# Transposed attention scores as pairs of 64-row products in two banks, with the masks and maxima added first and a new TensorE order

## The chip, the cores and the metric

The kernel runs on one Trainium2 chip, as one program on its 8 cores (two dies of four). Each core takes 8 of the 64 batch entries and all the weights; the cores do not exchange data. The metric is the device time in microseconds of the slowest core.

## What is computed

A gated cross-attention block and a gated mixture-of-experts block, in float32. The part of the reference around which the change lies, cut:

```
att = einsum('bhqd,bhkd->bhqk', qp, kp) * (1.0 / sqrt(hd))      # 16 heads of 16, 256 queries, 120 keys
att = where(causal & mask, att, -1e9)
att = softmax(att, axis=-1)
y   = einsum('bhqk,bhkd->bhqd', att, vp)                         # then y @ Wo + bo
x   = x + tanh(g_xattn[0]) * y
x   = x + tanh(g_ffn[0]) * moe(layernorm(x))                     # router, top 2 of 16 experts, capacity 32
```

The queries come from `layernorm(x)`, keys and values from the context; all three projections have a bias. The router's softmax, the choice of two experts, the dispatch into slots and the experts' gated products follow.

## The kernel before, in words

All engines run lists written out by hand, each in its order; semaphores named in `Steps` tie them together (`upto(name, b)` is the count after step `name` of entry `b`). The 8 entries pass through a software pipeline: `step(b)` on every engine holds work of entry b-1 (after the softmax), of entry b (maxima, scores, values) and of entry b+1 (projections). After step 7 come the experts' stages, which the change doesn't touch.

Queries, keys and their low halves are kept as "hi" and "lo" parts in float32r, so a head of 16 becomes a contraction of `QK = 64` rows. `qT[:, u, :]` holds two heads (2u in rows 0 to 63, 2u+1 in rows 64 to 127) for 256 queries. `kbd[:, h, :]` holds the keys of head h in the 64 rows of that head; its other 64 rows are zero.

For entry b TensorE forms the scores twice. `maxima(b, units)` (unit u: 128 queries, 4 heads) puts the mask with one bf16 product of 512 columns and the scores with two products of 256 columns into a bank `ps_max`; VectorE reduces each bank to row maxima (L700, `maxima` there) into `shiftq`. `shifts` turns these and the mask's rows with four transposes (L1164), ScalarE copies them to `shiftT` (L485). `scores(b, units)` then forms the transposed scores (120 keys x 256 queries, two heads to a bank, four banks in turn: ps_score0, ps_score1, ps_max0, ps_max1): for each head one product of `kbd` with `qT` over all 128 rows (L1180) and one of `shift` with `shiftT` that adds mask and maximum (L1181). ScalarE's `exps` (L490) takes the exponential of a bank into `pT`, and `values` (L1194) multiplies by the values.

Around that, in `step(b)` on TensorE: `project_q(b+1, 0)` and `(b+1, 1)` (L1108, six products each, the second one releases step `q`), `attend(b-1)` (L1217, the output projection), `turn_normed(b-1)` (L1225, four transposes of the second layernorm's result `xn2`), `logits(b-1)` (L1233), `turn_k` (L1121), `values` and `turn_q` (L1133). VectorE's list in a step, after the last maxima, is: `split_k(b+1)`, `residual(b-1)` with the moments (L771, L658, L663; waits for `attend`), `bias_q(b+1)` (L732; waits for step `q`), `rows(b+2)` (L690, L692), `norm_again(b-1)` (L668; makes `xn2`), `split_q(b+1)` (L739, L747). `turn_normed(b-1)` waits for `xn2`.

## Time and profile before

| | us |
|---|---|
| median of 3 runs | 284.52 (282.08 to 286.0) |
| span of the profiled execution, slowest core | 283.4 |
| spans of the 8 cores | 267.4 to 283.4 |
| PE / DVE / ACT / POOL busy in it | 246.5 / 201.8 / 130.3 / 98.4 |

The record holds no device time of the profiled execution apart from its span; median and span lie 1.1 us apart. Busy times are sums over the span; matmuls overlap in the array, and so a busy PE says how long at least one was under way. The eight steps take the stretch from about 28 to 190 us of the span, the experts the rest.

### The profile page before, as it was taken

The page shows a single profiled execution, that of the slowest core. Times are in us where ns is not written, and L with a number is a line of the kernel's source. Part 1 is how long each engine was busy: PE and PEld are TensorE (multiplying, and loading weights), DVE is VectorE, ACT ScalarE, POOL GpSimd, SP SyncE. Part 2 cuts the span into 40 slices and gives each one's busy share as a digit, 9 for nine tenths or more (in the row PEclk, how much of TensorE's full clock was granted, in tenths as well). Part 3 has the DMA queues.
Part 4 walks back from the last instruction along what each step waited for, and adds up shares of the span by engine and source line. Part 5 has one row for each costly group of instructions (what it writes and reads, how often), then busy time and mean ns, then how long its engine had stood idle before and what let it go on. Part 6 is the DMA issues. An engine that isn't in the chain of part 4 may idle for free. (4 is left out here: it accounts for less than half of the span.)

```text
span 283.4 us, 5262 instructions; the slowest of 8 cores (267.4 to 283.4 us)
## 1 busy us (share of the span) xinstructions
PE 246.5 (87%) x2036; PEld 203.4 (72%) x2036; DVE 201.8 (71%) x474; ACT 130.3 (46%) x259; POOL 98.4 (35%) x145
## 2 busy tenths in 40 slices
PE   4755789989989989989989989899998993899942
PEld 1533577888888887887887887778896662896742
DVE  3165687897897997897899877754688870468534
ACT  2063239349359268278377275365243530133400
POOL 4077343043236136136136030000143178540550
PEclk9775899999999999999999999999999998699987
DMA  6799025940200200200200000000000564340844
GB/s 149 145 163 278 11 61 145 346 164 3 59 2 0 62 0 2 59 0 10 54 1 1 2 0 2 0 2 0 2 0 1 159 170 105 108 131 3 265 114 140
DMA packets 19255, 20.69 MB, mean 73 GB/s; under 512 B 4128, under 2 KB 16288, under 8 KB 19232
## 3 DMA queue, kind: packets, MB, share of 16 engines
q1 hardware_dynamic: 13408, 14.20, 17.8%
q0 software_dynamic: 1152, 3.15, 4.3%
q10 hardware_dynamic: 4672, 3.02, 4.0%
q8 instruction: 16, 0.26, 0.4%
q14 instruction: 7, 0.06, 0.1%
HBM read 15.12 MB, written 5.24 MB: 72 GB/s over the span
## 5 line engine op out<-in xcount | busy, mean ns | idle before, releaser
L700 DVE TENSOR_REDUCE shiftq<-ps_max 128x4 fp32r<-128x480 f32 x64 | 39.1, 650 | 16.2 <-PE ps_max L1155 16.1
L1155 PE MATMUL ps_max<-kbd,qT 128*128 128x256 f32 x128 | 34.6, 381 | 0.0
L1155 PEld LDWEIGHTS ps_max<-kbd,qT 128*128 128x128 f32 x128 | 25.5, 199 | 2.2 <-issue 0.3
L1151 PE MATMUL ps_max<-maskneg,bigident 128*128 128x512 bf16 x64 | 25.4, 396 | 1.5 <-DVE shiftq L700 1.5
L360 POOL TENSOR_TENSOR veps<-mv,epst 128x2 f32<-128x2 f32 x8 | 1.6, 194 | 67.6 <-DVE mv L663 67.6
L1133 PEld LDWEIGHTS ps_in<-ident_r,qcat 128*128 128x128 f32 x128 | 12.3, 145 | 11.6 <-issue 8.3
L490 ACT ACTIVATE work<-ps_score 120x512 f32<-120x512 f32 x32 | 17.5, 601 | 6.6 <-PE ps_score L1181 6.6
L1133 PE MATMUL ps_in<-ident_r,qcat 128*128 128x128 f32 x128 | 14.7, 262 | 4.8 <-ACT qT L503 3.2
L490 ACT ACTIVATE work<-ps_max 120x512 f32<-120x512 f32 x32 | 17.6, 615 | 0.0
L503 ACT CAST qT<-ps_in 128x512 fp32r<-128x512 f32 x32 | 17.3, 596 | 0.4 <-PE ps_in L1133 0.4
L1194 PE MATMUL ps_out<-work,vext 120*32 120x256 f32 x256 | 17.0, 385 | 0.0
L1321 PE MATMUL ps_out<-wp,hid 128*32 128x256 f32 x256 | 15.4, 383 | 1.8 <-DVE hid L906 1.8
L1180 PE MATMUL ps_score<-qT,kbd 128*120 128x256 f32 x64 | 16.1, 286 | 0.6 <-ACT shiftT L485 0.6
L1180 PE MATMUL ps_max<-qT,kbd 128*120 128x256 f32 x64 | 16.4, 290 | 0.0
L1181 PE MATMUL ps_max<-shiftT,shift 128*120 128x256 f32 x64 | 15.7, 280 | 0.0
L1181 PE MATMUL ps_score<-shiftT,shift 128*120 128x256 f32 x64 | 15.6, 279 | 0.0
L473 ACT CAST kcat<-kf 120x512 fp32r<-120x512 f32 x8 | 5.0, 619 | 22.4 <-DVE kf L716 17.5
L1217 PE MATMUL ps_out<-wo,yT 128*128 128x256 f32 x64 | 15.1, 379 | 0.0
L485 ACT CAST shiftT<-ps_max 128x256 fp32r<-128x256 f32 x16 | 5.2, 376 | 21.2 <-PE ps_max L1164 21.2
L747 DVE SCALAR_TENSOR_TENSOR qcat<-rows_qy,qscale,qcat 128x256 fp32r<-128x256 f32 x32 | 13.9, 492 | 0.4 <-ACT qcat L478 0.4
L1291 PE MATMUL ps_score<-work,wg 128*128 128x128 f32 x64 | 11.2, 296 | 3.2 <-issue 3.2
L1291 PEld LDWEIGHTS ps_score<-work,wg 128*128 128x128 f32 x64 | 9.6, 207 | 5.3 <-issue 5.2
(190 smaller groups left out, 674.0 us busy)
## 6 DMA issues: line engine op xcount, KB each, us to landing
wp<-in_L_ffn_w_proj SPq DMA_DIRECT2D x1, 2048.0 KB, 18.3
xin<-in_x ACTq DMA_DIRECT2D x6, 256.0 KB, 2.8
outputs<-staged SPq DMA_DIRECT2D x3, 512.0 KB
outputs<-yu SPq DMA_DIRECT2D x3, 512.0 KB
out<-x SPq DMA_DIRECT2D x6, 256.0 KB
cin<-in_ctx ACTq DMA_DIRECT2D x6, 120.0 KB, 2.9
xin<-in_x SPq DMA_DIRECT2D x2, 256.0 KB, 6.2
out<-x ACTq DMA_DIRECT2D x2, 256.0 KB
```

Of the source, the lines that this page charges most:

```text
L490: nc.scalar.activation(pT[0:S2, 2 * u:2 * u + 2, :], score_banks[u % 4][0:S2, :] .rearrange("p (h t) -> p h t", h=2), ACT.Exp).then_inc(ac ...
L503: nc.scalar.copy(qT[:, 4 * f:4 * f + 4, t * P:(t + 1) * P], ps["in"][f][:, :].rearrange("p (g t) -> p g t", g=4)).then_inc(act_a.sem, 1)
L700: V.tensor_reduce(shiftq[:, s, t, quad // 2, 4 * (quad % 2):4 * (quad % 2) + 4], ps["max"][u % 2][:, :].rearrange("p (h k) -> p h k", h=4) ...
L1133: ins = tr(ps["in"][f][:, g * P:(g + 1) * P].bitcast(F32R), flat(qcat[:, t])[:, (4 * f + g) * P:(4 * f + g + 1) * P], ident_r[:, :])
L1151: mm(bank[:, :].rearrange("p (h k) -> p h k", h=4), bigident[:, :], maskneg[:, s, t, :].unsqueeze(1).broadcast_to([P, 4, SP2]), start=True ...
L1155: ins = mm(bank[:, p * 2 * SP2:(p + 1) * 2 * SP2], qT[:, g, t * P:(t + 1) * P], kbd[:, HP * g:HP * (g + 1), :].rearrange("p h k -> p (h k) ...
L1180: mm(dst, kbd[:, h, 0:S2], qT[:, u, :], start=True, stop=False)
L1181: ins = mm(dst, shift[:, h % MH, :], shiftT[:, h // MH, :], start=False, stop=True)
L1194: ins = mm(bank[32 * j:32 * (j + 1), (g % 2) * T:(g % 2 + 1) * T], vext[:, b % 2, 4 * g + j, :], pT[0:S2, 4 * g + j, :], start=True, stop= ...
L1217: ins = mm(ps["out"][1][:, t * C:(t + 1) * C], yT[:, c, t * P:(t + 1) * P], wo[:, c, :], start=c == 0, stop=c == CC - 1)
L1291: ins = mm(hidden_banks[u % 4][:, (2 * p + m) * P:(2 * p + m + 1) * P], w[:, 2 * u + p, c, :], xe[:, c, 2 * u + p, :], start=c == 0, stop= ...
L1321: ins = mm(ps["out"][f][j * CAP:(j + 1) * CAP, (q % 2) * C:(q % 2 + 1) * C], hid[:, e, b * CAP:(b + 1) * CAP], wp[:, e, :], start=True, st ...
```

## The change

Each half of the scores (four units, eight heads) is now a call `scores(b, half)`. First come the eight `shift` products of its four banks; of the two of a bank, the first has `start` set and the second writes the other half of the bank without it. Then come the eight score products, each over the 64 rows of its head alone, in pairs: one of rows 0 to 63 into one bank and one of rows 64 to 127 into the next, so that the heads of a pair lie in two banks. The assignment of heads to banks changes for that (`head_of`), and `exps` writes each bank to two heads of `pT` that are two apart. In TensorE's step `maxima(b, (6, 7))` moves ahead of `project_q(b+1, 0)`, `shifts(b)` ahead of `attend(b-1)`, and `project_q(b+1, 1)` behind the first half of the scores; `turn_normed(b-1)` stands ahead of the second half, which is four units and was two. ScalarE's third and fourth exponentials move ahead of `split_q(b+1)`. VectorE's and GpSimd's lists are unchanged.

```
@@ exps
-                    nc.scalar.activation(pT[0:S2, 2 * u:2 * u + 2, :], score_banks[u % 4][0:S2, :]
+                    nc.scalar.activation(pT[0:S2, head_of(u, 0):head_of(u, 1) + 1:2, :], score_banks[u % 4][0:S2, :]
@@ step on ScalarE
                 if cur:
                     shifts(b)
-                    exps(b, range(2))
+                    exps(b, range(4))
                 if nxt:
                     split_q(b + 1)
-                if cur:
-                    exps(b, range(2, 4))
@@ on TensorE;   head_of = lambda u, p: 4 * (u // 2) + 2 * p + u % 2
-            def scores(b, units):
+            def scores(b, half):
+                units = range(4 * half, 4 * half + 4)
                 for u in units:
-                    bank = score_banks[u % 4]
                     if u >= 4:
                         pe.wait_ge(act_s.sem, act_s.upto(f"e{u - 4}", b))
...
                     for p in range(2):
-                        h = 2 * u + p
-                        dst = bank[0:S2, p * T:(p + 1) * T]
-                        mm(dst, kbd[:, h, 0:S2], qT[:, u, :], start=True, stop=False)
-                        ins = mm(dst, shift[:, h % MH, :], shiftT[:, h // MH, :], start=False, stop=True)
-                    ins.then_inc(pe_s.sem, 1)
+                        h = head_of(u, p)
+                        mm(score_banks[u % 4][0:S2, p * T:(p + 1) * T], shift[:, h % MH, :], shiftT[:, h // MH, :],
+                           start=p == 0, stop=False, skip_group_check=True)
+                for v in units[::2]:
+                    for p in range(2):
+                        for u in (v, v + 1):
+                            h = head_of(u, p)
+                            rows = slice(QK * (h % HP), QK * (h % HP + 1))
+                            ins = mm(score_banks[u % 4][0:S2, p * T:(p + 1) * T], kbd[rows, h, 0:S2], qT[rows, h // HP, :],
+                                     start=False, stop=True, skip_group_check=True)
+                            if p == 1:
+                                ins.then_inc(pe_s.sem, 1)
```

How the lists of the engines stand, in step 1 (steps 2 to 6 read the same). TensorE from the maxima to the output projection; L1108 is `project_q(b+1, 0)`, L1151 and L1155 are the maxima's units 6 and 7, L1217 is `attend(b-1)`, L1164 `shifts(b)`. Before:

```order
L1108 MATMUL ps_in<-wq,xnT 128x256 [waits dve_a]
L1108 MATMUL ps_in<-wq,xnT 128x256 x5
L1151 MATMUL ps_max<-maskneg,bigident 128x512 [waits dve_b,dve_k,gps_r]
L1155 MATMUL ps_max<-kbd,qT 128x256 x2
L1151 MATMUL ps_max<-maskneg,bigident 128x512 [waits dve_b]
L1155 MATMUL ps_max<-kbd,qT 128x256 x2
L1217 MATMUL ps_out<-wo,yT 128x256 [waits act_d]
L1217 MATMUL ps_out<-wo,yT 128x256 x3
L1164 MATMUL ps_max<-ident_r,shiftq 128x128 [waits dve_b]
L1164 MATMUL ps_max<-ident_r,shiftq 128x128
L1164 MATMUL ps_max<-ident_r,shiftq 128x128 [waits dve_b]
L1164 MATMUL ps_max<-ident_r,shiftq 128x128
```

The same place after (lines there stand 1 lower up to L1163 and 6 higher from `attend` on):

```order
L1150 MATMUL ps_max<-maskneg,bigident 128x512 [waits dve_b,dve_k,gps_r]
L1154 MATMUL ps_max<-kbd,qT 128x256 x2
L1150 MATMUL ps_max<-maskneg,bigident 128x512 [waits dve_b]
L1154 MATMUL ps_max<-kbd,qT 128x256 x2
L1107 MATMUL ps_in<-wq,xnT 128x256 [waits dve_a]
L1107 MATMUL ps_in<-wq,xnT 128x256 x5
L1163 MATMUL ps_max<-ident_r,shiftq 128x128 [waits dve_b]
L1163 MATMUL ps_max<-ident_r,shiftq 128x128
L1163 MATMUL ps_max<-ident_r,shiftq 128x128 [waits dve_b]
L1163 MATMUL ps_max<-ident_r,shiftq 128x128
L1223 MATMUL ps_out<-wo,yT 128x256 [waits act_d]
L1223 MATMUL ps_out<-wo,yT 128x256 x3
```

The first query projection and the maxima have changed places, and so have the turned maxima and the output projection.

TensorE around `turn_normed(b-1)` (L1225), before; the second query projection stands 24 score products ahead of it:

```order
L1180 MATMUL ps_score<-qT,kbd 120x256 [waits act_s]
L1181 MATMUL ps_score<-shiftT,shift 120x256
L1180 MATMUL ps_score<-qT,kbd 120x256
L1181 MATMUL ps_score<-shiftT,shift 120x256
L1225 MATMUL ps_out<-ident,xn 128x128 [waits dve_d]
L1225 MATMUL ps_out<-ident,xn 128x128 x3
L1180 MATMUL ps_max<-qT,kbd 120x256 [waits act_s]
```

After, from the first half's pairs (L1185) through the second query projection (L1107) and `turn_normed` (L1231) to the second half:

```order
L1185 MATMUL ps_score<-qT,kbd 120x256 x4
L1185 MATMUL ps_max<-qT,kbd 120x256 x4
L1107 MATMUL ps_in<-wq,xnT 128x256 [waits dve_a]
L1107 MATMUL ps_in<-wq,xnT 128x256 x5
L1231 MATMUL ps_out<-ident,xn 128x128 [waits dve_d]
L1231 MATMUL ps_out<-ident,xn 128x128 x3
L1178 MATMUL ps_score<-shiftT,shift 120x256 [waits act_s]
```

The second query projection now stands right ahead of `turn_normed`, with nothing in between.

ScalarE in the same step, before; L478 is `split_q(b+1)`, L517 the copy of the turned `xn2`:

```order
L485 CAST shiftT<-ps_max 128x256 [waits pe_b] x2
L490 ACTIVATE work<-ps_score 120x512 [waits pe_s] x2
L478 ACTIVATE qcat<-rows_qy,qscale 128x32x16 [waits dve_a]
L490 ACTIVATE work<-ps_max 120x512 [waits pe_s] x2
L517 COPY yT<-ps_out 128x512 [waits pe_d]
```

After:

```order
L486 CAST shiftT<-ps_max 128x256 [waits pe_b] x2
L491 ACTIVATE work<-ps_score 120x2x256 [waits pe_s] x2
L491 ACTIVATE work<-ps_max 120x2x256 [waits pe_s] x2
L479 ACTIVATE qcat<-rows_qy,qscale 128x32x16 [waits dve_a]
L518 COPY yT<-ps_out 128x512 [waits pe_d]
```

`split_q` stands behind the fourth exponential.

## Rows read from the trace of the kernel before

**Rows 1.** Busy us (instructions) of PE, PEld, DVE, ACT, POOL; clock, DMA share, GB/s.

```profile
90.00:111.00 21.00, 20.25 (x176) 17.56 (x174) 17.81 (x42) 12.99 (x27) 8.28 (x14) 1.00 0.09 22
```

**Rows 2.** Timeline of PE in one step; start us, us, what, idle before.

```profile
90.15 0.39 PE L1151 MATMUL ps_max<-maskneg,bigident 128*128 128x512 bf16 x1
...
95.98 0.96 PE L1108 MATMUL ps_in<-wq,xnT 128*128 128x256 f32 x6
...
96.79 0.39 PE L1151 MATMUL ps_max<-maskneg,bigident 128*128 128x512 bf16 x1
...
97.72 1.89 PE L1217 MATMUL ps_out<-wo,yT 128*128 128x256 f32 x8
...
99.25 0.64 PE L1164 MATMUL ps_max<-ident_r,shiftq 128*128 128x128 f32 x4
...
99.73 0.96 PE L1108 MATMUL ps_in<-wq,xnT 128*128 128x256 f32 x6
...
100.53 0.32 PE L1180 MATMUL ps_score<-qT,kbd 128*120 128x256 f32 x1
...
103.15 0.28 PE L1180 MATMUL ps_score<-qT,kbd 128*120 128x256 f32 x1
103.26 0.28 PE L1181 MATMUL ps_score<-shiftT,shift 128*120 128x256 f32 x1
104.29 0.66 PE L1225 MATMUL ps_out<-ident,xn 128*128 128x128 f32 x4 [0.75 <-DVE xn L668]
104.70 0.36 PE L1180 MATMUL ps_max<-qT,kbd 128*120 128x256 f32 x1
...
105.71 0.97 PE L1233 MATMUL ps_out<-wr,yT 128*128 128x16 f32 x8
...
106.54 0.85 PE L1121 MATMUL ps_score<-ident_r,kcat 120*128 120x120 f32 x8
...
107.32 1.07 PE L1194 MATMUL ps_out<-work,vext 120*32 120x256 f32 x16
...
108.32 0.87 PE L1133 MATMUL ps_in<-ident_r,qcat 128*128 128x128 f32 x8
...
110.83 0.39 PE L1151 MATMUL ps_max<-maskneg,bigident 128*128 128x512 bf16 x1
```

**Rows 3.** Timeline of DVE in the same step.

```profile
95.80 1.21 DVE L700 TENSOR_REDUCE shiftq<-ps_max 128x4 fp32r<-128x480 f32 x2
...
97.45 1.22 DVE L700 TENSOR_REDUCE shiftq<-ps_max 128x4 fp32r<-128x480 f32 x2 [0.43 <-PE ps_max L1155]
...
99.64 0.75 DVE L771 SCALAR_TENSOR_TENSOR x<-ps_out,tg_x,xb 128x512 f32<-128x512 f32 x1 [0.38 <-PE ps_out L1217]
...
101.39 0.66 DVE L732 TENSOR_TENSOR rows_qy<-ps_in,bqb 128x512 f32<-128x512 f32 x1
...
102.62 1.61 DVE L668 TENSOR_SCALAR xn<-x,mv,rstd 128x256 f32<-128x256 f32 x2
```

**Rows 4.** Timeline of ACT, the first exponentials of that step.

```profile
101.24 1.09 ACT L490 ACTIVATE work<-ps_score 120x512 f32<-120x512 f32 x2 [0.82 <-PE ps_score L1181]
```

**Rows 5.** Timeline of PE in step 7, columns as in rows 2.

```profile
179.78 1.89 PE L1217 MATMUL ps_out<-wo,yT 128*128 128x256 f32 x8
...
185.47 0.66 PE L1225 MATMUL ps_out<-ident,xn 128*128 128x128 f32 x4
```

**Rows 6.** Busy time and granted clock in late stretches, columns as in rows 1.

```profile
235.00:245.00 10.00, 4.58 (x20) 3.85 (x20) 0.92 (x3) 1.46 (x3) 8.02 (x9) 0.72 0.30 83
...
270.30:273.50 3.20, 0.00 (x0) 0.00 (x0) 0.71 (x2) 0.59 (x1) 2.39 (x4) 1.00 0.42 111
273.60:276.80 3.20, 3.12 (x14) 3.06 (x15) 1.60 (x5) 0.00 (x0) 0.68 (x1) 0.50 0.51 156
```

**Rows 7.** Timeline of PE in step 0, two units of the maxima.

```profile
28.45 0.63 PE L1151 MATMUL ps_max<-maskneg,bigident 128*128 128x512 bf16 x1
...
29.32 0.65 PE L1151 MATMUL ps_max<-maskneg,bigident 128*128 128x512 bf16 x1
```

More of the change, by code:

```diff
@@ L187, in build @@
         hidden_banks = ps["score"] + ps["in"]
+        head_of = lambda u, p: 4 * (u // 2) + 2 * p + u % 2
         ident_in, wk_in, wv_in, wq_in, biases_in = (sem(n) for n in "ident_in wk_in wv_in wq_in biases_in".split())
@@ L1354, in step @@
                     pe.wait_ge(gps_c.sem, gps_c.upto("q_lo"))
+                maxima(b, (6, 7))
                 if nxt:
                     project_q(b + 1, 0)
-                maxima(b, (6, 7))
+                shifts(b)
                 if prev:
                     attend(b - 1)
-                shifts(b)
+                scores(b, 0)
                 if nxt:
                     project_q(b + 1, 1)
-                scores(b, range(6))
                 if prev:
                     turn_normed(b - 1)
-                scores(b, range(6, 8))
+                scores(b, 1)
                 if prev:
```

## The prediction

> **What bounds the kernel now.** The list of cores first: the slowest core's span is 283.4 us, and the median of the runs is 284.52, so I work against the span and add 1.1 at the end. Then busy time by stretch: in 21 us of the steady steps PE is busy 20.25 us, DVE 17.81, ACT 12.99, at a granted clock of 1.00, that is at the upper level of 2.4 GHz [rows 1]. Then PE's timeline through one step. The steps repeat: their period is 20.68 us (unit 0 of the maxima starts at 90.15 and, a step later, at 110.83). In it PE's list runs without a pause worth naming but one: the last product ahead of `turn_normed` starts at 103.26, a slot of 0.12 later PE is free at 103.38, and L1225 starts at 104.29 [rows 2]. PE waits there 0.91 us for `xn2`, which DVE finishes at 102.62 + 1.61 = 104.23 [rows 3]. So the kernel is bound by PE's list in order, with one stall of 0.9 us a step set by DVE's list. An edit is worth what it does to the sum of PE's slots, and to the time at which `xn2` is there compared with the time at which PE's list gets to it.
>
> **Part 1: the products themselves.** The 16 `shift` products and 16 score products of an entry keep their number. Before, each takes a slot of 0.116 us (103.15 to 103.26, [rows 2]); the 16 `shift` products keep it. The 16 score products become 8 pairs. The trace of before has no product over 64 rows, so I bound a pair. If the two run at once it is one slot, 0.116; if not, two, 0.23. Between lies the case in which the products overlap but the two weight loads follow one another. The nearest row for a load is the transposes L1121, which need a load each and stream only 120 columns: 8 of them take 0.78 us to the next group (106.54 to 107.32), of which I count 0.10 as the change of tiling that follows, so 0.085 each, 0.16 for two. I take 0.16, because that loads are not free is seen and that they would run side by side is not. Eight pairs at 0.16 are 1.28 us against 1.86: -0.58 per step; the ends are -0.93 and 0.
>
> The nearest rows for packing are `values`, products into 32 columns of the array each: 16 of them start every 0.05 us and are through in 1.0 us (107.32 to 108.32, [rows 2]), while one such float32 product in `attend` takes 0.19 (8 in 1.53, 97.72 to 99.25). Four at once do run at once here. The Trainium skill (TensorE: Matmul & The Clock Gate, "Measured speedup vs the span model") gives 3.07 times for four row tiles; at that efficiency a pair would cost, as an estimate, 0.15, and the sum would be the same within 0.1 us a step.
>
> Changing from whole-array products to 32-column ones and back costs slots. Into `values` it is the 0.10 just counted; out of it, it is what 1.00 leaves after 16 products at a quarter of an `attend` product each (0.19 by the slots, 0.24 by 1.89 over 8, so 0.77 to 0.94): 0.06 to 0.23, and I take 0.13. I take the same for 64-row products: 0.10 in and 0.13 out, twice per step, +0.46. The bounds are 0 and 0.16 for each of the four (a product's length of 0.28 less its slot of 0.12), so 0 to 0.64. The Trainium skill (TensorEngine Tiling, "Key Properties") says that changing the tiling mode drains the engine; the 0.10 and 0.13 agree with it, and by it the pairs pay four drains a step where the kernel before pays none at this place.
>
> So the products, which look like the point of the change, come to -0.58 + 0.46 = -0.1 us of PE time a step, between -0.9 and +0.6.
>
> **Part 2: the new order, followed through steps 1 to 5.** I carry the step of [rows 2] and [rows 3] with its clock times.
> - `maxima` 6 and 7 no longer have a projection of 0.81 us (95.98 to 96.79) ahead of them. Unit 6 needs the bank of unit 4, unit 7 that of unit 5. DVE reduces 4 and 5 from 95.80 to 97.01, the first done at about 96.40. So unit 6 starts at 96.45 (PE waits 0.47), unit 7 at 97.05, and PE is free at 97.51 (two units take 0.93, 96.79 to 97.72).
> - `project_q(b+1, 0)`, 0.81: to 98.32. DVE's last reduction needs unit 7, which is 0.20 earlier than before, and ends at 98.33 where it was 98.67. `shifts` starts at 98.37 and takes 0.48 (99.25 to 99.73): to 98.85.
> - `attend`, 1.53: 98.85 to 100.4. It starts 1.13 later than at 97.72, and so does `residual` on DVE: 100.77 for 99.64. ScalarE's copies of the shift rows (ahead of the exponentials) are hidden by it.
> - First half of the scores: 8 slots 0.93, in 0.10, four pairs 0.64, out 0.13: 100.4 to 102.2.
> - `project_q(b+1, 1)`: 102.2 to 103.0, its result at 102.2 + 0.96 + 0.04 = 103.2. Before, it started at 99.73, and DVE's `bias_q` never waited for it: it came at 101.39, when the residual's moments were through. Now the moments are through at 102.5 and DVE waits until 103.2.
> - From the start of `bias_q` to that of `turn_normed` DVE needs 104.29 - 101.39 = 2.90 us (`bias_q`, `rows`, and the 1.61 of `norm_again`; [rows 3]). That puts `turn_normed` at 106.1. PE has had nothing else since 103.0, because the second half of the scores is queued behind it.
>
> This is the step of the argument with most weight: the stall ahead of `turn_normed` grows from 0.9 to 3.1 us, and `turn_normed` starts 1.8 us later in the step than before. The 24 products that used to cover `bias_q` and `norm_again` now stand ahead of the projection and behind the stall.
>
> Behind `turn_normed`, before: 0.41, then 8 products to 105.71, then `logits`, `turn_k`, `values`, `turn_q` to 110.83, together 6.54. After: 16 products instead of 8, of which 8 as pairs: 0.93 + 0.10 + 0.64 + 0.13 = 1.80 for 0.93, +0.87. ACT can follow: its first exponential came 0.7 after the scores began and each takes 0.54 [rows 2, 4]. After the change the first of the second half is ready about 1.9 after `turn_normed` starts and the fourth is done at 4.1; `turn_k` wants the second bank free (3.0) and gets to it at 3.3. What ACT does later in the step (`turn_k`, `yu`, `qT`) ends about 7.7 after `turn_normed`, the last copy but one at about 7.3, and the next maxima come at 7.4. No wait is added there, but a slack of tenths is all there is.
>
> A step is thus 1.8 + 0.87, some 2.65 us longer. With pairs at 0.116 it is 2.3, with pairs at 0.23 it is 3.3; an `attend` of 1.7, half-way between its slots' 1.53 and its 1.89, adds 0.2: 2.3 to 3.5.
>
> **Part 3: the other steps.** Step 6 has no `rows(b+2)` (101.96 to 102.56 in the step above): 2.05. Step 7 has no projection and no `bias_q`: `shifts` waits for DVE's last reduction (about 0.9 behind unit 7's slot) and pushes `attend` by 1.45; `turn_normed` follows `attend` by the DVE chain of 185.47 - 179.78 = 5.7 us as before [rows 5] less a wait under 0.1, so +1.4, and +0.87 behind it: 2.25. Step 0 has no entry before it. There the second half waits for four exponentials: the first bank is ready 1.4 us after the scores start, the fourth exponential done at 3.6, then one bank's adds, the pairs and two changes, 4.7 where 32 slots were 3.7: 1.1 (0 to 1.5). Sum: 1.1 + 5 x 2.65 + 2.05 + 2.25 = 18.7 us; ends 1.0 + 11.5 + 1.7 + 1.8 = 16 and 1.5 + 17.5 + 2.9 + 3.0 = 25. ScalarE's reorder and the strided output of the exponentials I cost at nothing: the stall of PE covers both, and even 0.1 per exponential ends ahead of `turn_k`.
>
> **Part 4: the clock.** A pause of 0.9 us leaves the granted clock at 1.00 in every step [rows 1]. After 3.2 us and more without a product (270.3 to 273.5) it reads 0.50, the lower level of 1.2 GHz, for at least the next 3.2 us with PE busy all the time [rows 6]. And in 235 to 245, where PE is busy 4.58 of 10 us in short pieces, the mean is 0.72. The new pause of 3.1 us is nearest to the 3.2, so I expect the clock to fall after most of them. At 0.50 a unit of the maxima takes 0.87 (28.45 to 29.32, [rows 7]) against 0.46; over 3.4 us that loses 1.6 us, and since a part of the stretch will lie in the pause and a part on transposes, which lose less, I take 1.3. Seven steps have a pause of 2.3 us or more; with five falls +6.5 us (0 to 12).
>
> **Sum.** 283.4 + 18.7 + 6.5 = 308.6 of span, 309.7 of time.
>
> **The rivals.**
> 1. *The clock holds.* The pause is 3.1, not 3.2, and not all of it need count. Then 283.4 + 18.7 + 1.1 = 303.2. Against it: the nearest row that shows a pause of this size shows a fall.
> 2. *The two products don't run at once* (the change doesn't do what it says). 8 pairs at 0.23 for 0.16 add 0.6 a step, 5 in 8 steps, with the clock falling too: 309.7 + 5 = 315. For it: no 64-row product in the trace. Against it: four at a time do run in `values`.
> 3. *Not slower: the stall doesn't grow.* One mechanism: `xn2` is there when PE's list gets to `turn_normed`. Then the old 0.91 goes, the products give -0.1 to -0.5, and the earlier maxima cost 0.65: -0.4 to -0.8 a step, 283.4 - 8 x 0.6 + 1.1 = 280. The point from which it decides: the time from the end of the second projection to `xn2` would have to be under about 0.7 us for the step not to grow; the rows make it 2.9 and more, and DVE's list, in which `bias_q` stands ahead of `norm_again`, is unchanged. What is left for it is an error of mine in who waits for whom.
>
> **How the numbers follow.** Forecast as written (303 to 316): 0.58. Clock holds, 299 to 305: 0.20. No overlap, 312 to 321: 0.12. Not slower: 0.04. The rest, 0.06, are delays of half the size, around 292 to 298, if some of the chain runs beside PE in a way I don't see. The range of 8 in 10 must take in the first and most of the second: 299 to 318. A measurement here tells about 2% from no change, 5.7 us, so 279 to 290 counts as the same. Faster by over 2%: 0.02. Within: 0.05. Slower: 0.93.
>
> **What the profile after would show.** Right: the stall ahead of `turn_normed` (released by DVE's L668) at about 3 us in steps 1 to 5 and 2.5 in 6, DVE's `bias_q` released by PE's projection, the same unit of the maxima every 23.3 us at full clock, the clock at 0.50 for one stretch in most steps. A pair's slots in a sequence of four pairs show 0.12, 0.16 or 0.23. Wrong: steps of 21 us or less, `turn_normed` without a wait, or second-half scores that start ahead of it. If the steps are right and the total still under 303, the clock held.

## The result and the profile after

| | before | after |
|---|---|---|
| median of 4 runs each | 284.94 (282.08 to 286.0) | 317.56 (315.75 to 321.33) |
| ratio, 95% interval | | 1.1175 (1.0954 to 1.1396) |
| profiled execution: time, span of the slowest core | 283.4 span | 318.61, 316.7 span |

The change makes the kernel 11.8% slower. The forecast was 309.7, with a range of 299 to 318: the time lies at the upper edge of the range, 7.9 us above the forecast. In some executions of any kernel here, the one before too, several cores of a die stand at a lower granted clock than the others (0.81 for long stretches), so medians below are over all runs of a kernel, and the reasoning goes by steps at full clock.

The list of cores comes first; span and mean granted clock:

```profile
core 0: 290.9 us, clock 0.955
core 1: 308.2 us, clock 0.897
...
core 3: 309.2 us, clock 0.889
...
core 6: 316.7 us, clock 0.876
```

The cores differ by 26 us, and they differ in their clock. So the reading starts on core 0, in a step in which the clock held, and goes on to core 3, on which it fell in every step. On core 0 the first unit of the maxima starts at 65.73 and, a step later, at 88.67. The columns of the first fence are those of [rows 1]:

```profile
65.73:88.67 22.94, 20.10 (x173) 16.52 (x173) 17.19 (x42) 12.76 (x27) 7.90 (x13) 1.00 0.08 19
```

A step takes 22.94 us, 2.26 more than the 20.68 of before, while PE is busy about as long as in a step before. PE's timeline on core 0, the answer to [rows 2]:

```profile
72.17 0.38 PE L1150 MATMUL ps_max<-maskneg,bigident 128*128 128x512 bf16 x1 [0.36 <-DVE shiftq L699]
...
74.47 1.96 PE L1223 MATMUL ps_out<-wo,yT 128*128 128x256 f32 x8
76.08 0.83 PE L1178 MATMUL ps_score<-shiftT,shift 128*120 128x256 f32 x4
76.74 0.63 PE L1178 MATMUL ps_max<-shiftT,shift 128*120 128x256 f32 x4
77.30 0.49 PE L1185 MATMUL ps_score<-qT,kbd 64*120 64x256 f32 x4
77.63 0.39 PE L1185 MATMUL ps_max<-qT,kbd 64*120 64x256 f32 x4
77.95 0.97 PE L1107 MATMUL ps_in<-wq,xnT 128*128 128x256 f32 x6
81.28 0.66 PE L1231 MATMUL ps_out<-ident,xn 128*128 128x128 f32 x4 [2.36 <-DVE xn L667]
```

`turn_normed` (L1231) waits 2.36 us for `xn2`, where it waited 0.75 before. Below I give a pause from the start of PE's last product ahead of it to its own start, since that can be compared between kernels: 1.03 before, 2.63 after (2.43 in step 6, 2.47 in step 7). The same wait in DVE's and GpSimd's timelines, the answer to [rows 3]:

```profile
76.47 0.75 DVE L770 SCALAR_TENSOR_TENSOR x<-ps_out,tg_x,xb 128x512 f32<-128x512 f32 x1 [1.83 <-PE ps_out L1223]
...
78.97 0.69 DVE L731 TENSOR_TENSOR rows_qy<-ps_in,bqb 128x512 f32<-128x512 f32 x1 [0.67 <-PE ps_in L1107]
79.58 0.39 DVE L689 TENSOR_REDUCE anyk<-allow 128x2 f32<-128x240 f32 x1
80.00 0.59 DVE L691 TENSOR_SCALAR qscale<-anyk 128x2 f32<-128x2 f32 x1
80.50 0.72 DVE L667 TENSOR_SCALAR xn<-x,mv,rstd 128x256 f32<-128x256 f32 x2
```

```profile
79.30 1.26 POOL L355 TENSOR_TENSOR xb<-xin,bob 128x512 f32<-128x512 f32 x1
```

`bias_q` (L731) now waits for the query projection, as forecast. But `norm_again` (L667) takes 0.72 us where it took 1.61: GpSimd's sum (L355) is nearly through when it starts. Before, the two began together, `norm_again` at 102.62 [rows 3] and the sum at 102.47:

```profile
102.47 1.29 POOL L354 TENSOR_TENSOR xb<-xin,bob 128x512 f32<-128x512 f32 x1
```

Core 3 shows what the pause does to the clock. Busy time and granted clock around one step's end, and the PE rows that begin the last stretch:

```profile
86.90:97.10 10.20, 10.20 (x73) 7.32 (x71) 4.49 (x14) 5.44 (x10) 3.76 (x6) 0.50 0.00 0
97.20:114.20 17.00, 14.19 (x103) 12.01 (x100) 12.30 (x29) 7.58 (x15) 4.02 (x7) 1.00 0.10 26
114.30:124.50 10.20, 10.20 (x72) 7.21 (x70) 4.38 (x14) 5.44 (x10) 3.77 (x6) 0.50 0.01 2
```

```profile
113.62 0.66 PE L1231 MATMUL ps_out<-ident,xn 128*128 128x128 f32 x4 [2.34 <-DVE xn L667]
114.03 0.99 PE L1178 MATMUL ps_score<-shiftT,shift 128*120 128x256 f32 x4
...
115.81 0.78 PE L1185 MATMUL ps_score<-qT,kbd 64*120 64x256 f32 x4
116.39 0.63 PE L1185 MATMUL ps_max<-qT,kbd 64*120 64x256 f32 x4
```

The clock reads 1.00 up to 0.6 us after the end of the pause (113.62 to 114.20), then 0.50 (1.2 GHz) for 10.2 us, with PE busy in all of them. The first four of the 64-row products take 0.58 us to the next group (115.81 to 116.39), where on core 0 they take 0.33 (77.30 to 77.63). This comes back in each of core 3's steps 1 to 6, each of them 27.3 us long (27.1 the last).

Over all cores, 39 of the 48 steps 1 to 6 hold such a fall. 20 last 3.4 us, 2 last 6.8 and 17 last 10.2; the step grows by 1.3 (at times 1.5), 2.9 and 4.0 to 4.4 us. The slowest core before (core 1) and after (core 6), by where their time goes:

| us | before | after | of the list | of the clock |
|---|---|---|---|---|
| start to the maxima of entry 0 | 28.45 | 27.15 | | |
| step 0 | 20.34 | 20.47 | 0.1 | |
| steps 1 to 6 | 124.2 | 155.6 | 13.3 | 18.1 |
| step 7 to `turn_normed` | 12.49 | 13.92 | 1.4 | |
| to the first dispatch | 4.28 | 8.66 | 0.7 | 3.6 |
| dispatch, first expert | 43.7 | 44.8 | | 1.1 |
| the rest | 49.9 | 46.1 | | |

The middle rows add 38.4 us: 15.6 of longer lists and 22.8 of the clock. Start and rest give 5.1 back; they vary among cores in any kernel here (the rest is 38.6 to 55.8 us over the cores of before). Core 1 of before had a mean clock of 0.93 in its step 0, so this pair of cores shows less of step 0's longer list than cores at full clock do.

### The profile page after: what moved, and what is told of

Read it like the earlier page. It is cut to its first block and busy times, and to the rows that moved or that the text cites. A ratio compares the mean times of both kernels' runs of the same rounds, so it can differ in the third digit from the quotient of the medians.

```text
span 316.7 us, 5262 instructions; the slowest of 8 cores (290.9 to 316.7 us)
## 1 busy us (share of the span) xinstructions
PE 271.6 (86%) x2036; PEld 214.4 (68%) x2036; DVE 196.2 (62%) x474; ACT 132.1 (42%) x259; POOL 97.7 (31%) x145
## 5 line engine op out<-in xcount | busy, mean ns | idle before, releaser
L1200 PE MATMUL ps_out<-work,vext 120*32 120x256 f32 x256 | 23.8, 510 | 0.0
L1132 PEld LDWEIGHTS ps_in<-ident_r,qcat 128*128 128x128 f32 x128 | 13.9, 157 | 10.1 <-issue 8.2
L1231 PE MATMUL ps_out<-ident,xn 128*128 128x128 f32 x32 | 6.6, 342 | 16.3 <-DVE xn L667 16.3
L1132 PE MATMUL ps_in<-ident_r,qcat 128*128 128x128 f32 x128 | 16.3, 283 | 0.9 <-DVE qcat L746 0.6
L1327 PE MATMUL ps_out<-wp,hid 128*32 128x256 f32 x256 | 15.4, 383 | 1.8 <-DVE hid L905 1.8
L1231 PEld LDWEIGHTS ps_out<-ident,xn 128*128 128x128 f32 x32 | 4.2, 169 | 17.9 <-DVE xn L667 17.9
L1223 PE MATMUL ps_out<-wo,yT 128*128 128x256 f32 x64 | 15.6, 387 | 0.0
L770 DVE SCALAR_TENSOR_TENSOR x<-ps_out,tg_x,xb 128x512 f32<-128x512 f32 x8 | 6.0, 752 | 14.4 <-PE ps_out L1223 14.4
L1178 PE MATMUL ps_score<-shiftT,shift 128*120 128x256 f32 x64 | 13.9, 347 | 0.6 <-ACT shiftT L486 0.6
L509 ACT COPY yu<-ps_out 128x512 f32<-128x512 f32 x16 | 9.4, 588 | 12.0 <-PE ps_out L1200 11.6
L347 POOL TENSOR_TENSOR cT<-cin,cT 128x240 fp32r<-128x240 f32 x7 | 5.1, 725 | 28.8 <-ACT cT L465 28.8
L1150 PEld LDWEIGHTS ps_max<-maskneg,bigident 128*128 128x128 bf16 x64 | 6.1, 96 | 10.2 <-issue 5.0
```

What stands on the lines that cost most here:

```text
L1132: ins = tr(ps["in"][f][:, g * P:(g + 1) * P].bitcast(F32R), flat(qcat[:, t])[:, (4 * f + g) * P:(4 * f + g + 1) * P], ident_r[:, :])
L1150: mm(bank[:, :].rearrange("p (h k) -> p h k", h=4), bigident[:, :], maskneg[:, s, t, :].unsqueeze(1).broadcast_to([P, 4, SP2]), start=True ...
L1178: mm(score_banks[u % 4][0:S2, p * T:(p + 1) * T], shift[:, h % MH, :], shiftT[:, h // MH, :], start=p == 0, stop=False, skip_group_check=True)
L1200: ins = mm(bank[32 * j:32 * (j + 1), (g % 2) * T:(g % 2 + 1) * T], vext[:, b % 2, 4 * g + j, :], pT[0:S2, 4 * g + j, :], start=True, stop= ...
L1223: ins = mm(ps["out"][1][:, t * C:(t + 1) * C], yT[:, c, t * P:(t + 1) * P], wo[:, c, :], start=c == 0, stop=c == CC - 1)
L1327: ins = mm(ps["out"][f][j * CAP:(j + 1) * CAP, (q % 2) * C:(q % 2 + 1) * C], hid[:, e, b * CAP:(b + 1) * CAP], wp[:, e, :], start=True, st ...
```

## The experiments

The experiments ran in four sets; the median of the kernel before in them was 284.15, 286.05, 285.68 and 287.0. A "full-clock step" is a step among 1 to 5 without a fall. "Whole array" means score products over 128 rows as before, "pairs" the 64-row ones. Falls are counted in the profiled execution, steps 1 to 6 of all eight cores.

| kernel | products | full-clock step | pause | falls in 48 steps (over 3.4 us) | median us |
|---|---|---|---|---|---|
| before | whole array | 20.68 | 1.03 | 0 | 284 to 287 |
| after | pairs | 22.94 | 2.63 | 39 (19) | 317.56 |
| e1_fill | pairs | 22.95 | 0.35, filled | 0 | 304.3 |
| e2_order | whole array | 23.02 | 2.55 | 24 (0) | 310.75 |
| e5_whole | whole array | 23.03 | 2.54 | 27 (3) | 310.74 |
| e4_q_back | pairs | 22.75 | 2.63 | 34 (0) | 310.68 |
| e3_products | pairs | 21.50 | 2.21 | 29 (28) | 306.83 |
| e3_fill | pairs | 21.51 | 0.28, filled | 0 | 296.61 |
| e8_e3_whole | whole array | 21.60 | 1.94 | 1 | 293.73 |
| e7_tn_early | whole array | 21.60 | 1.94 | 5, all in step 1 | 291.89 |
| c3_tn_last | pairs | 21.63 | 0.47 | 0 | 294.62 |
| c1_bias_first | whole array | 20.05 | 0.39 | 2, both in step 1 | 282.83 |

**e1_fill: work in the pause, so that the clock holds.**

```
+                    fill(b, 11)     # 11 bf16 products of ones, 128x512, into a free bank, used by nothing
                     turn_normed(b - 1)
```

> The changed kernel with 11 bf16 products of 512 columns (all ones, into the free bank ps_in0) in PE's list ahead of turn_normed in steps 1 to 7; they fill some 2.4 us of the pause and their result is never read. Theory A (the pause lets the granted clock fall, and the fall is what the time has beyond the longer list): every step from 1 on takes 22.9 to 23.2 us on every core, the clock stays at 1.00 through the steps, and the time is 284.9 + 6 x 2.3 + 2 = 301 us, 298 to 304. Theory B (the falls cost little, the time is in the list itself or in slots that the trace does not show well): within 1% of the changed kernel, 314 to 320 us. Should the filling delay turn_normed, the steps show it as more than 23.2 us.

304.3 us (300.62 to 314.24), 13.3 less than the changed kernel, although only work was added. PE's timeline on core 0 shows the pause filled:

```profile
80.37 0.97 PE L1114 MATMUL ps_in<-wq,xnT 128*128 128x256 f32 x6
81.18 2.55 PE L1097 MATMUL ps_in<-ones 128*128 128x512 bf16 x11
83.70 0.66 PE L1238 MATMUL ps_out<-ident,xn 128*128 128x128 f32 x4
```

The stretch 60 to 150 us of core 3, in which the changed kernel has a granted clock of 0.78, now reads:

```profile
60.00:150.00 90.00, 88.09 (x709) 68.53 (x709) 66.74 (x164) 50.74 (x100) 30.30 (x51) 1.00 0.09 20
```

Steps 2 to 5 are 22.93 to 22.97 on all eight cores. So the clock part is shown: it is what the idle time ahead of `turn_normed` does to the rest of the step, and it is worth 13 us by the medians (22.8 on core 6 of the profiled execution). The slowest core of e1_fill's profiled execution has a span of 298.8, 15.4 above the 283.4 of before, and that is the longer list. The median is 20 us above that of before, and 3 above my 301; where the other 4 to 5 us lie is not shown.

**e2_order: the new order with the old products** (and the old banks, mask and maximum added after each product).

```
-                scores(b, 0)
+                scores(b, range(4))     # two products of 128 rows per head, in turn, as before
```

> The changed kernel's order on PE and ACT, with the products as before: each head over all 128 rows, followed by its shift product, no pairs, old heads per bank. Theory A (the order makes the loss, the pairs are worth 0.2 us a step): a pause of 2.2 to 2.6 us ahead of turn_normed, 23.0 to 23.3 us a step at clock 1.00, falls of the clock as in the changed kernel; 314 to 323 us. Theory B (the adds-first form and the tiling changes make a good part of the loss): under 310 us, steps of 22.5 us or less.

310.75 (309.89 to 320.44). The full-clock step is 23.02: the order alone makes the step 2.34 us longer, and the pairs take 0.08 of it back. The time was under the 314 to 323 that I expected; in the profiled execution the falls were fewer (24 for 39) and none lasted more than 3.4 us.

**e5_whole: the changed kernel with one thing undone.** Adds first, two banks and order stay; only the rows of a product go back to 128.

```
-  kbd[rows, h, 0:S2], qT[rows, h // HP, :]
+  kbd[:, h, 0:S2], qT[:, h // HP, :]
```

> The changed kernel with the score products over all 128 rows (the other 64 rows of kbd are zero, so the sums are the same), in the same order and into the same banks: no two at once and no change of tiling. Theory A (a half's pairs save 8 slots of 0.118 less 4 pairs of 0.112 less two changes of 0.19, that is 0.1 us): steps at clock 1.00 of 23.1 to 23.2 us for 22.94, the time within 2% of the changed kernel, 311 to 322 us. Theory B (the pairs really halve the products, 0.45 us per half): steps of 23.8 us. Theory C (the pairs make the falls of the clock longer, since falls of 10.2 us were seen only with pairs): falls of 3.4 us only, 305 to 311 us.

310.74 (306.55 to 314.98), step 23.03, pause 2.54. PE on core 1:

```profile
79.79 0.63 PE L1185 MATMUL ps_score<-qT,kbd 128*120 128x256 f32 x4
80.26 0.63 PE L1185 MATMUL ps_max<-qT,kbd 128*120 128x256 f32 x4
80.73 0.87 PE L1107 MATMUL ps_in<-wq,xnT 128*128 128x256 f32 x6
...
83.86 0.66 PE L1231 MATMUL ps_out<-ident,xn 128*128 128x128 f32 x4 [2.26 <-DVE xn L667]
```

Eight products take 0.94 us (79.79 to 80.73), and the projection behind them 0.87. In the changed kernel they take 0.65 and 0.97. So the pairs save 0.2 us a half by these rows, and a tenth with the change of tiling ahead of them. In the first half that tenth goes into the pause (2.54 to 2.63), since `xn2` comes when it comes; only the second half's reaches the step. Adding first and the two banks cost nothing: e2_order and e5_whole agree. Of its 27 falls 24 lasted 3.4 us, as theory C had it; three on one core lasted 10.2.

**e4_q_back: the step of the prediction with most weight, undone alone.**

```
-                scores(b, 0)
                 if nxt:
                     project_q(b + 1, 1)
+                scores(b, 0)
```

> The changed kernel with one move undone: project_q(b+1, 1) stands ahead of the first half of the scores again, everything else as changed. Theory A (this move makes the pause by putting bias_q behind it): bias_q no longer waits for PE, xn2 comes 0.7 to 0.9 us earlier, but one projection of 0.7 us less stands behind the scores' first half, so that the pause is 1.2 to 1.9 us in place of 2.5, the step 22.0 to 22.4 us, and the clock falls seldom or never: 293 to 302 us. Rival (the delayed attend sets the pause by itself): pause still 2.3 us or more, falls as before, over 310 us.

310.68 (306.73 to 314.44), step 22.75, pause still 2.63. Had the projection's place made the pause by itself, most of it would be gone. DVE, GpSimd and PE on core 0:

```profile
104.45 0.66 DVE L731 TENSOR_TENSOR rows_qy<-ps_in,bqb 128x512 f32<-128x512 f32 x1
...
105.69 1.60 DVE L667 TENSOR_SCALAR xn<-x,mv,rstd 128x256 f32<-128x256 f32 x2
```

```profile
105.55 1.27 POOL L355 TENSOR_TENSOR xb<-xin,bob 128x512 f32<-128x512 f32 x1
```

```profile
104.59 0.40 PE L1185 MATMUL ps_max<-qT,kbd 64*120 64x256 f32 x4
107.35 1.12 PE L1231 MATMUL ps_out<-ident,xn 128*128 128x128 f32 x4 [2.36 <-DVE xn L667]
```

`bias_q` waits for nothing and starts right behind the moments. But `norm_again` meets GpSimd's sum again (it runs from 105.55 to 106.82) and takes 1.60. So two effects nearly cancel: the wait of `bias_q`, 0.67 us in the changed kernel, is gone, but from `bias_q` to `turn_normed` it is 2.90 us for 2.31. The move of the projection is worth 0.19 us a step and, with the sum where it is, nothing of the pause. All 34 falls lasted 3.4 us, and the median is 7 us under the changed kernel's; why none was longer is open.

**e3_products: the new products in the order of before,** with `turn_normed` between the halves, which are of four units. ScalarE's list is that of before too.

```
-                maxima(b, (6, 7))
                 if nxt:
                     project_q(b + 1, 0)
-                shifts(b)
+                maxima(b, (6, 7))
                 if prev:
                     attend(b - 1)
-                scores(b, 0)
+                shifts(b)
                 if nxt:
                     project_q(b + 1, 1)
+                scores(b, 0)
                 if prev:
                     turn_normed(b - 1)
```

> The changed products (adds first, pairs, halves of four units) in the order of before: project_q(b+1, 0) ahead of maxima 6 and 7, attend ahead of shifts, project_q(b+1, 1) ahead of the scores; turn_normed stands between the halves, after 16 products where 24 stood before. Theory A: xn2 comes at the same time as before, the pause is 0.9 plus the slots of the 8 products gone from ahead of it, 1.7 to 2.0 us; a step is 21.3 to 21.6 us, the clock holds in the steps, 288 to 292 us. Theory B (a pause over 1 us is enough for the clock to fall): some steps show 0.50 and the time is over 295 us. Theory C (pairs make up for it): 282 to 286 us.

306.83 (304.87 to 309.72). The pause is 2.21 and the full-clock step 21.50, but the clock falls in 29 of 48 steps, nearly always for 6.8 or 10.2 us. My main theory had the clock hold at a pause this short (288 to 292 us); the rival with falls came true.

**e3_fill: the same with nine fill products in the pause** (five in step 7).

> The kernel with the changed products in the order of before (as e3_products), with 9 bf16 products of 512 columns (5 in step 7) filling the pause ahead of turn_normed; their result is never read. Theory A (its loss over the 0.8 us a step of the list is the clock): all steps from 1 on 21.5 us on every core, clock at 1.00, 284 + 7 = 291 us, 288 to 294. Theory B (something else in the pair form costs): still over 300 us.

296.61 (292.93 to 297.3), 10.2 less than e3_products; all steps 2 to 6 are 21.50 to 21.53 at clock 1.00. The clock is the cause here too. The time is above my 288 to 294: in step 0, where nothing was filled, all eight cores had a fall, and the step took 22.4 to 24.6 us.

**e7_tn_early and e8_e3_whole: the place of `turn_normed` alone.** The first is the kernel before with four units on each side of `turn_normed`; the second is e3_products with 128 rows.

```
-                scores(b, range(6))
+                scores(b, range(4))
                 if prev:
                     turn_normed(b - 1)
-                scores(b, range(6, 8))
+                scores(b, range(4, 8))
```

> The kernel before with one thing changed: turn_normed stands after four units of the scores where it stood after six, so 8 products go from ahead of the pause to behind it; products and all else as before. Theory A (the pause is the chain from attend to xn2, 6.6 us from start to start, less what stands in between on PE): pause 1.03 + 0.93 = 1.96 us between starts, 21.6 us a step at clock 1.00, and if a pause of this size lets the clock fall (it did at 2.2), 298 to 308 us; if it does not, 291 us. Rival (turn_normed's place does not matter, the second half is held back by the exponentials anyway): 20.7 us a step, 284 us.

> The kernel e3_products with the score products over all 128 rows (the other 64 rows of kbd are zero): order of before, turn_normed between the halves, adds first, no pairs. Its pause should be about 2.1 us between starts, for 2.2 in e3_products and 1.94 in e7_tn_early. Theory A (the size of the pause decides the falls of the clock, 1.94 is below and 2.2 above the point): falls as in e3_products or a little rarer, 298 to 308 us. Theory B (the pairs themselves make the clock fall sooner and stay low longer, because half as much time is spent on products): few falls or none, 289 to 296 us.

291.89 (288.58 to 297.55) and 293.73 (291.0 to 299.01), both with a step of 21.60 and a pause of 1.94. Moving eight products (0.93 us) from ahead of the wait to behind it makes the step 0.92 longer: all of it. None of the 80 steps 2 to 6 has a fall. PE on core 1 of e8_e3_whole, and its stretch 60 to 150:

```profile
97.98 0.63 PE L1187 MATMUL ps_max<-qT,kbd 128*120 128x256 f32 x4
100.27 0.66 PE L1233 MATMUL ps_out<-ident,xn 128*128 128x128 f32 x4 [1.67 <-DVE xn L669]
...
60.00:150.00 90.00, 83.34 (x732) 71.53 (x731) 72.26 (x174) 54.58 (x108) 33.77 (x57) 1.00 0.09 20
```

The same stretch of core 1 in e3_products, whose step is a tenth shorter at full clock:

```profile
60.00:150.00 90.00, 84.16 (x643) 69.02 (x643) 62.85 (x154) 48.57 (x93) 27.95 (x48) 0.85 0.11 20
```

In this order the pairs cost 13 us by the medians, and they do it by falls of the clock. What they save makes the pause longer (1.94 to 2.21); whether that or the pairs themselves bring the falls is the question of the next run.

**e9_fill1: e3_products with one fill product,** a pause of 2.00. It was to tell the length of the pause from the kind of product ahead of it.

> The kernel e3_products (pairs, order of before, turn_normed between the halves) with a single bf16 product of 512 columns filling 0.22 us of the pause, which leaves 2.0 us, as e8_e3_whole has with whole-array products (1.94). The step's length at clock 1.00 stays 21.5 us. Theory A (the size of the pause alone decides: 1.94 holds, 2.2 falls): no falls or few, 291 to 296 us as e8_e3_whole and e3_fill. Theory B (pairs ahead of and behind the pause leave less for the array to do in the same time and so bring the fall about at a pause that whole-array products survive): falls of 6.8 to 10.2 us remain in half of the steps or more, 300 to 307 us.

302.58 (300.5 to 303.42). On cores 0 to 5, 12 of 36 steps 1 to 6 have a fall, ten of them of 3.4 us and two of 10.2; cores 6 and 7, at 0.81 through most of the steps, are left out. That lies between the theories: with pairs and a pause of 2.00 a third of the steps have a fall, with whole-array products and 1.94 none. I can't say from it whether the 0.06 us or the pairs decide.

**c3_tn_last: `turn_normed` behind both halves.** ACT's and DVE's lists are moved to fit, and `turn_k` goes ahead of `logits`.

```
-                if prev:
-                    turn_normed(b - 1)
                 scores(b, 1)
                 if prev:
-                    logits(b - 1)
+                    turn_normed(b - 1)
                 if nxt:
                     turn_k(b + 1)
+                if prev:
+                    logits(b - 1)
```

> The changed kernel with turn_normed behind the second half of the scores and turn_k ahead of logits (ScalarE: the copy of the turned xn2 between the sixth and seventh exponential; VectorE: turn_k ahead of the logits' copy). Theory A (the loss is the pause, and work that needs nothing from xn2 can stand in it): turn_normed starts at the same time in the step as in the changed kernel, with the 16 products already done, the longest pause is under 1 us, the clock holds, a step is 21.1 to 21.4 us, 288 to 291 us. Rival (the exponentials' banks hold the second half back, so that the pause only moves): steps over 22 us.

294.62 (292.42 to 297.83), 23 us better than the changed kernel by moving one group of four transposes and what hangs on it, and still 9 us behind the one before. PE on core 4:

```profile
102.72 0.40 PE L1187 MATMUL ps_max<-qT,kbd 64*120 64x256 f32 x4
103.29 0.66 PE L1233 MATMUL ps_out<-ident,xn 128*128 128x128 f32 x4 [0.18 <-DVE xn L669]
```

The large pause is gone and no step from 1 to 6 has a fall. The step is 21.63 for the 21.1 to 21.4 that I expected, and the time 294.62 for 288 to 291: small waits stay, 0.36 at the maxima and 0.16 ahead of the second `values`, for DVE.

**c1_bias_first and c2_bias_late1: the kernel before, with GpSimd's sum out of `norm_again`'s way.** It sums `xb` (L354) ahead of the `rstd` of entry b-1; c2 does so only from step 2 on.

```
-                if prev:
-                    scale_out(b - 1)
                 if nxt:
                     with_bias(b + 1)
+                if prev:
+                    scale_out(b - 1)
```

> The kernel before with one change on GpSimd: with_bias(b+1) ahead of scale_out(b-1) in each step, so that it no longer runs beside VectorE's norm_again. Theory A (norm_again takes 1.61 us beside GpSimd's 1.29 us sum and 0.72 without it, as in the changed kernel): norm_again takes 0.7 to 0.9 us, the pause ahead of turn_normed shrinks from 1.03 between starts to 0.1 to 0.4, a step takes 19.9 to 20.2 us, 277 to 281 us. Rival (the sum only moves onto VectorE's residual or its moments, or delays the layernorm's rstd by as much): no change within 1%, norm_again short but later.

> As c1_bias_first, but in steps 0 and 1 the order of before (with_bias behind scale_out), since in step 1 with_bias(2) waits for the entry's load, which held back scale_out(0) and made pauses of 1.2 to 2.4 us there on five of eight cores. Expected: steps 2 to 6 of 20.05 us, step 1 of 20.7 without a fall of the clock; 1 to 2 us faster than c1_bias_first: 0.975 to 0.985 of before, some 279 to 282 us. Rival: no difference from c1_bias_first, since other parts (the start, the last stage) decide which core is the slowest.

282.83 (279.75 to 287.1, 6 runs; before 286.05, 283.27 to 293.28, 11 runs) and 282.61 (279.83 to 287.31, 8 runs; before 285.68, 283.6 to 311.77, 11 runs). 12 of their 14 runs are at or under 283.65, and 2 of the 22 of before. So this is the best version, about 3 us or 1% below the kernel before. By the medians alone 1% would be the same; the step, shorter on all eight cores, and the 14 runs make the case. DVE and GpSimd on core 1 of c1_bias_first:

```profile
97.73 0.74 DVE L668 TENSOR_SCALAR xn<-x,mv,rstd 128x256 f32<-128x256 f32 x2 [0.31 <-POOL rstd L362]
```

```profile
95.41 1.29 POOL L354 TENSOR_TENSOR xb<-xin,bob 128x512 f32<-128x512 f32 x1 [4.51 <-DVE x L771]
96.66 0.19 POOL L360 TENSOR_TENSOR veps<-mv,epst 128x2 f32<-128x2 f32 x1
96.92 0.70 POOL L362 TENSOR_TENSOR rstd<-veps,power 128x2 f32<-128x2 f32 x1
```

`norm_again` takes 0.74 for the 1.61 of [rows 3], `rstd` is now the last wait, and the step falls from 20.68 to 20.05, as expected, though the time is not the 277 to 281 that I had. In step 1 of c1 five cores had a pause of 1.2 to 2.4 us, two of them with a fall; c2, which keeps step 1 as it was and had no fall, ran the same time, so that was not worth anything.

**The steps added up.** Read one after another, the full-clock steps split the 2.26 us by edit. The second projection's place is 0.19 (22.94 to 22.75, e4_q_back). The rest of the order, that is the first projection behind the maxima, `shifts` ahead of `attend` and ScalarE's reorder, is 1.25 (22.75 to 21.50, e3_products); these were not taken apart. `turn_normed` after 16 products and not 24 is 0.92 (21.60 to 20.68, e7_tn_early), and the pairs give 0.10 back (21.60 to 21.50).

## Why the prediction went as it did

- **What bounds the kernel: right.** PE's list with one wait for `xn2` bounds both kernels. All that was gained or lost here came out of that wait or out of the clock behind it.
- **Part 1, the products: right in sum, not in the terms.** I took 0.16 a pair and 0.10 and 0.13 for the changes of tiling, -0.1 us a step. Within a pair the two start 3 to 4 ns apart, and from the second pair of a half on, pair follows pair after 0.112: the lower bound, full overlap. That agrees with the Trainium skill (TensorE: Matmul & The Clock Gate, "Why this matters for your kernels"), by which products in different row groups run at once and start no more than 4 ns apart. A change of tiling costs about 0.19 us, above both of my values and my upper bound of 0.16; of a change into pairs, half lies ahead of the first pair and half between it and the second (two pairs take 0.33 from 77.30 to 77.63, not 0.22). Eight pairs save 8 x (2 x 0.118 - 0.112) = 0.99, four changes cost 0.77, net -0.2; of that 0.09 reaches the step (e5_whole).
- **Part 2, the order: the size about right, one cause wrong.** From the maxima to `turn_normed` a step grew by 1.41 (forecast 1.8), behind it by 0.85 (0.87). Of the 1.41, 1.17 is that `attend` starts later in the step (7.57 before, 8.74 after; forecast 1.13), and 0.24 is the longer chain behind it (forecast 0.68). The full-clock step is 22.94 for 23.3, the wait 2.36 for 3.1. Two errors stand in it. First, I priced `norm_again` at 1.61 wherever it stands, but that was a price with GpSimd's sum beside it. Later in the step it took 0.72, while the small operation ahead of it (L691), now beside the sum, took 0.59 for 0.17; from `bias_q` to `turn_normed` it was 2.31 and not 2.90. Second, I put the pause down to `project_q(b+1, 1)`. e4_q_back refutes that: with it back in its place the pause is the same 2.63. What the projection's place costs DVE, the 0.67 of `bias_q`, is nearly given back by `norm_again` away from the sum (0.59). The pause is the chain from `attend` to `xn2`, 6.57 us before (97.72 to 104.29, [rows 2]) and 6.81 after (74.47 to 81.28), less PE's work in between. That work lost `shifts` (0.48), which went ahead of `attend`, and eight products (0.93), which went behind `turn_normed`. These two and the 0.24 of the chain make the 1.6 by which the pause grew; e7_tn_early shows the second share by itself, 0.92.
- **Part 3, the other steps: right.** Step 6 grew by 1.96 (forecast 2.05) and step 7 by 1.43 and 0.74 (2.25). Step 0 at full clock took 20.5 to 21.2 for 19.0 to 19.5, so 1 to 2 us (1.1). With five steps of 2.26 and 1.1 for step 0 the list adds 16.5 us (15.6 on the pair of cores in the table); forecast 18.7. That start and rest would give 5.1 back on the slowest core was in no term of mine.
- **Part 4, the clock: this step failed.** That the pause would bring the clock down was right (e1_fill), and the price of a fall of 3.4 us, 1.3, was right for the changed kernel. But I counted five such falls on the slowest core, 6.5 us with an upper bound of 12. Core 6 had one in each of its six steps, of 10.2, 10.2, 6.8, 10.2, 3.4 and 3.4 us, 18.1 us together, and one more after step 7's pause, 4.7: 22.8 us, three and a half times the term and nearly twice its bound. I had a row that showed half clock for *at least* 3.2 us [rows 6] and used it as the length. That fall did last 3.4 us, but the trace of before holds longer ones: on the same core the clock reads 0.50 from 239.4 to 246.2, with PE busy 4.34 of the 6.8 us, and on core 3 from 267.6 to 277.8, with PE busy 5.46 of 10.2. The stretch on core 3 above shows that PE's being busy does not end a fall in 3.4 us: it was busy in all of the 10.2. Also, the metric takes the slowest of eight cores; spans from 290.9 to 316.7 in one execution mean that the term had to be sized for the unluckiest core and not for a typical one. The forecast missed by only 7.9 us by luck: the clock was 16.3 too small, the list 3.1 too large, and start and rest gave 5.1 back.
- **The rivals.** "The clock holds" at 303.2 is what e1_fill builds, 304.3. "No overlap" is refuted by the pairs' starts. "The stall doesn't grow" is refuted by the wait of 2.36.

What stays open is what sets the length of a fall and which steps have one. With a pause of 2.2 to 2.6 some cores fall in every step and others in every second or third. Long falls came in the changed kernel (19 of 39) and in e3_products (28 of 29), seldom with whole-array products (3 of 51 in e2_order and e5_whole); but e4_q_back, which has pairs and a pause of 2.63, had none in 34. The two falls in step 1 of c1_bias_first, with whole-array products and pauses of 2.16 and 2.35, lasted 6.8 and 10.2. So pairs alone don't explain them.

## What to carry to other kernels

Before moving PE work, list what stands between the producer of a cross-engine chain and the product that waits for its end: where the product waits already, each microsecond of work moved to either side of that stretch is added to the wait (0.93 moved made the step 0.92 longer here). Size a PE pause twice, once as idle time and once as half clock behind it, for the slowest core; here 2.0 us and more between starts was enough in part of the steps, and cheap filler products or another order (c3_tn_last) took the clock part back. An operation's measured time holds only beside the neighbour it was measured with.

## What the runs showed of the hardware

- Falls of the granted clock followed pauses, start to start, of 2.0 us (12 of 36 steps), 2.2 (29 of 48) and 2.5 to 2.6 (24 to 39 of 48), never in the 80 steps at 1.94 (steps 2 to 6 of e7_tn_early and e8_e3_whole). They lasted 3.4, 6.8 or 10.2 us with PE busy for 81 to 100% of each, and cost 1.2 to 1.6, 2.9 and 4.0 to 4.4 us. In step 1 of e7_tn_early a core with a pause of 2.75 had no fall, so a pause of such a size doesn't always bring one.
- Two 64-row products in different row halves run at once, a pair every 0.112 us; going to that tiling or from it costs about 0.19 us each time.
- DVE's `norm_again` (a `TENSOR_SCALAR` on 2 x 256 columns) takes 0.72 to 0.74 us alone and 1.60 to 1.61 when it starts 0.14 to 0.15 us behind a GpSimd sum of 512 columns; a two-column `TENSOR_SCALAR` goes from 0.17 to 0.59. The GpSimd sum takes 1.26 to 1.29 in both cases, so it is DVE that waits. This agrees with the Trainium skill (SBUF — State Buffer, "Who interferes with whom"), by which a DVE `tensor_scalar` can run in a mode that contends with GpSimd for a shared port pair, and whichever issues first keeps the other out for its whole instruction.
